# Edge-counting windows: a running pass number, one signal per group of four matmuls, and the group's four narrow comparisons as one operation behind the wide ones

**Profiler page.** How to read it: one execution, slowest core, us unless ns; L and a number is a source line. 1 busy time by engine, 2 the same in 40 slices (tenths; PEclk the granted TensorE clock), 3 DMA queues, 4 the chain that set the end, 5 groups by cost and what they waited for, 6 DMA issues and landing times.

```text
span 2475.8 us, 36703 instructions
## 1 busy us (share of the span) xinstructions
PE 1983.8 (80%) x13300; PEld 1520.2 (61%) x13300; DVE 1369.0 (55%) x2732; ACT 776.2 (31%) x1601; POOL 788.4 (32%) x719
## 2 busy tenths in 40 slices
PE   4968988899778988988976497577789999793991
PEld 3735655566557677677665476533678888683770
DVE  5487566766597577577277664712683124651111
ACT  2442222201565465364254443210330001220110
POOL 4550002100575366365343243410123401401002
PEclk9989999999889999999988799588799999885995
DMA  6210000021600000000100131278311200024554
GB/s 190 81 45 20 14 14 20 11 81 51 242 14 7 26 14 14 26 14 14 32 1 1 61 79 57 66 305 323 66 33 58 64 1 1 1 82 128 204 191 137
DMA packets 84320, 172.68 MB, mean 70 GB/s; under 512 B 20049, under 2 KB 50161, under 8 KB 80075
## 3 DMA queue, kind: packets, MB, share of 16 engines
q1 hardware_dynamic: 69211, 131.88, 15.8%
q0 software_dynamic: 12800, 32.85, 4.4%
q10 hardware_dynamic: 2160, 5.90, 0.6%
HBM read 134.61 MB, written 37.38 MB: 69 GB/s over the span
## 4 chain that ended last, share of the span: by engine, by line
PE 55%; DVE 23%; DMA 6%; issue 5%; ACT 5%; POOL 2%; SPq 2%; DVEq 1%; POOLq 0%; ACTq 0%
PE bank L636 13%; PE bank L638 13%; PE bank L637 13%; PE bank L632 9%; PE bank L721 3%; DVE WK L1624 3%; DVE WK L1811 3%; DVE WK L1817 2%; DVE R1t L1835 2%; DVE WK L1839 2%; DMA WK<-in_L_ffn_wo_dram 2%; DMA R1t<-scr_xm 2%; ACT WK L1217 2%; PE bank L665 2%; ACT WK L1209 2%
## 5 line engine op out<-in xcount | busy, mean ns | idle before, releaser
L1479 POOL TENSOR_TENSOR WK<-WK 125x250 f32<-125x250 f32 x225 | 167.6, 745 | 272.4 <-DVE WK L1817 258.5
L636 PE MATMUL bank<-WK 125*128 125x250 f16 x800 | 229.9, 287 | 9.1 <-issue 9.1
L637 PE MATMUL bank<-WK 125*128 125x250 f16 x800 | 228.1, 285 | 0.0
L638 PE MATMUL bank<-WK 125*128 125x250 f16 x800 | 227.3, 284 | 0.0
L1482 POOL TENSOR_TENSOR WK<-WK 125x1250 f16<-125x1250 f32 x50 | 143.1, 2863 | 67.4 <-ACT WK L1192 67.4
L1705 DVE TENSOR_SCALAR CTt<-CTt 125x125 f16 x416 | 124.7, 300 | 67.4 <-issue 36.7
L1706 DVE TENSOR_SCALAR R1t<-CTt,MISC 125x500 f16 x416 | 151.3, 364 | 0.0
L1811 DVE SCALAR_TENSOR_TENSOR WK<-WK,MISC 125x1250 f32<-125x1250 f32 x50 | 111.4, 2227 | 52.8 <-ACT WK L1209 52.8
L636 PE MATMUL bank<-CTt,RTt 128*125 128x384 f16 x360 | 120.4, 334 | 23.4 <-DVE RTt L1622 23.4
L721 PE MATMUL bank<-R1t,CTt 125*125 x416 | 106.3, 394 | 32.5 <-DVE R1t L1706 24.9
L1217 ACT ACTIVATE WK<-WK,MISC 125x250 f32<-125x250 f32 x250 | 103.9, 491 | 81.3 <-DVE WK L1811 81.3
(11 more groups left out here) (369 smaller groups left out, 5629.0 us busy)
## 6 DMA issues: line engine op xcount, KB each, us to landing
CTt<-in_L_ffn_W_dram POOLq DMA_DIRECT2D x16, 1152.0 KB, 10.0
WK<-in_L_ffn_wi_dram SPq DMA_DIRECT2D x12, 1152.0 KB, 10.9
WK<-in_L_ffn_wo_dram SPq DMA_DIRECT2D x12, 1152.0 KB, 13.8
R1t<-in_L_gnn_W_dram SPq DMA_DIRECT2D x64, 128.0 KB, 2.3
WK<-in_L_mix_W_qkv_dram SPq DMA_DIRECT2D x18, 384.0 KB, 3.7
scr_in<-CTt SPq DMA_DIRECT2D x1, 6912.0 KB, 29.2
WK<-in_L_mix_w_qkv_dram SPq DMA_DIRECT2D x18, 384.0 KB, 3.1
CTt<-in_L_gnn_W_dram SPq DMA_DIRECT2D x4, 1536.0 KB, 10.5
```

The source lines that it names most:

```text
L636: nc.tensor.matmul(o, lhsT[0], rhs[0], start=first, stop=False)
L637: nc.tensor.matmul(o, lhsT[0], rhs[1], start=False, stop=False)
L638: return nc.tensor.matmul(o, lhsT[1], rhs[0], start=False, stop=last)
L1479: do(g.tensor_tensor(S, U[0:TP, 0, :] if t == 1 else S, U[0:TP, t, :], ALU.add), sem("P_sums") if t == t0 + HT - 1 else None)
```

**Timings so far.**

- time, median of 3 (lowest to highest): 2477.42 us (2477.33 to 2477.48)
- the profiled execution: time, span: 2477.52 us, 2475.8 us
- busy share PE, DVE, ACT, POOL: 80%, 55%, 31%, 32%
- chain that ended last: PE, DVE, DMA, issue, ACT: 55%, 23%, 6%, 5%, 5%
- window matmuls (L721) on that chain: 3%
- window comparisons on VectorE: narrow (L1705), wide (L1706), busy: 124.7 us, 151.3 us

**Computes.**

```python
src = jax.random.randint(key2, (40000,), 0, 1250); dst = jax.random.randint(key3, (40000,), 0, 1250)
_o = jnp.argsort(dst, stable=True); src = src[_o]; dst = dst[_o]
...
e = leaky_relu(as_n[src] + ad_n[dst], 0.2)               # layer 0, per head, loops added
ex = exp(e - segment_max(e, dst)[dst])
alpha = ex / (segment_sum(ex, dst)[dst] + 1e-16)
out = segment_sum(alpha[:, :, None] * h[src], dst)
...
out = segment_sum(h[row] * norm[:, None], col) + b       # layer 1
```

**Patch.** Before, the table packs a window's two bounds and a base into one word, which each engine loads and unpacks with shifts and masks. Each half of a group (two columns) has its own wait and signal, and a column's narrow comparison stands before its wide one. Afterwards the passes (one group in one window) are numbered through from FIRST = 80. TensorE's loop runs over the pass numbers themselves, so that the loop variable is the value that it waits for; VectorE loads the two group bounds and a shift, and adds the shift. A group has one wait and one signal on each side. VectorE makes the four wide matrices first and then the four narrow ones in one TENSOR_TENSOR of 125 x 4 x 125 with both inputs broadcast; for that, the columns of places are stored group by group.

```diff
-BIAS = 2 * NG
+FIRST = NG
 RING = 4
@@ TensorE @@
-            close(mm(ps[0:1, 2 * NW:3 * NW], tab[:, 2:3], upper[0:NW, 0:NW], True, True))
-            pe.sem_inc(sem("onehots_used"), BIAS + 2 * RING)
+            close(mm(ps[0:1, 2 * NW:3 * NW + 1], tab[:, 2:3], upper[0:NW, 0:NW + 1], True, True))
+            pe.sem_inc(sem("onehots_used"), FIRST + RING - 1)
...
-                packed = pe.value_load(trow_i[0:1, w:w + 1], min_val=0, max_val=2 ** 31 - 1)
-                g0, g1, base = pe.snap(packed & 127), pe.snap((packed >> 7) & 127), pe.snap(packed >> 16)
+                n0 = pe.value_load(pass_i[0:1, w:w + 1], min_val=FIRST, max_val=FIRST + NG * NW)
+                n1 = pe.value_load(pass_i[0:1, w + 1:w + 2], min_val=FIRST, max_val=FIRST + NG * NW)
                 nc.tensor.matmul(ps[0:TP, 0:500], zero16[0:TP, 0:TP], iota16[0:TP, 0:500], start=True, stop=False)
-                with pe.Fori(g0, g1) as g:
-                    half0 = pe.snap(base + g * 2)
-                    slot = pe.snap(half0 & 7)
-                    for half in range(2):
-                        pe.wait_ge(sem("onehots_ready"), half0 + (half + 1))
-                        for q in range(2 * half, 2 * half + 2):
-                            ins = nc.tensor.matmul(ps[0:TP, 0:500], lo_ring[0:TP, bass.ds(slot * 252 + 126 * q, TP)],
-                                                   key_ring[0:TP, bass.ds(slot * 1000 + 500 * q, 500)], start=False, stop=False)
-                        ins.then_inc(sem("onehots_used"), 1)
+                with pe.Fori(n0, n1) as n:
+                    pe.wait_ge(sem("onehots_ready"), n)
+                    slot = pe.snap(n & (RING - 1))
+                    for q in range(4):
+                        ins = nc.tensor.matmul(ps[0:TP, 0:500], lo_ring[0:TP, bass.ds(slot * 504 + 126 * q, TP)],
+                                               key_ring[0:TP, bass.ds(slot * 2000 + 500 * q, 500)], start=False, stop=False)
+                    ins.then_inc(sem("onehots_used"), 1)
@@ VectorE: table @@
-                do(V.tensor_copy((key_cols, lo_cols)[a][0:TP, 0:320], bank("edgeT", a)[0:TP, 0:320]), freed("edgeT", a))
+                o = (key_cols[0:TP, 0:320], lo_cols[0:TP, 0:320].rearrange("p (g q) -> p q g", q=QG))[a]
+                ps = bank("edgeT", a)[0:TP, 0:320]
+                do(V.tensor_copy(o, ps.rearrange("p (q g) -> p q g", q=QG) if a else ps), freed("edgeT", a))
...
-            do(V.tensor_copy(trow_h[:, :, 0], ps[0:1, NW:2 * NW]))
-            do(V.tensor_scalar(trow[:, 0:NW], ps[0:1, 0:NW], -2.0, float(BIAS), ALU.mult, ALU.add))
-            do.settle()
-            do(V.scalar_tensor_tensor(trow_h[:, :, 1], ps[0:1, 2 * NW:3 * NW], 2.0, trow[:, 0:NW], ALU.mult, ALU.add), freed("tables"))
+            do(V.tensor_copy(from_i, ps[0:1, 0:NW]))
+            do(V.tensor_copy(upto_i, ps[0:1, NW:2 * NW]))
+            do(V.tensor_scalar(pass_i, ps[0:1, 2 * NW:3 * NW + 1], float(FIRST), None, ALU.add))
+            do(V.tensor_scalar(trow[:, 0:NW], ps[0:1, 0:NW], -1.0, float(FIRST), ALU.mult, ALU.add))
+            do.settle()
+            do(V.tensor_tensor(shift_i, ps[0:1, 2 * NW:3 * NW], trow[:, 0:NW], ALU.add), freed("tables"))
...
-            v.sem_inc(sem("onehots_ready"), BIAS)
+            v.sem_inc(sem("onehots_ready"), FIRST - 1)
@@ VectorE: window @@
-                packed = v.value_load(trow_i[0:1, w:w + 1], min_val=0, max_val=2 ** 31 - 1)
-                g0, g1, base = v.snap(packed & 127), v.snap((packed >> 7) & 127), v.snap(packed >> 16)
+                g0 = v.value_load(from_i[0:1, w:w + 1], min_val=0, max_val=NG - 1)
+                g1 = v.value_load(upto_i[0:1, w:w + 1], min_val=1, max_val=NG)
+                shift = v.value_load(shift_i[0:1, w:w + 1], min_val=1, max_val=FIRST + NG * NW)
                 with v.Fori(g0, g1) as g:
-                    half0 = v.snap(base + g * 2)
-                    slot = v.snap(half0 & 7)
-                    for half in range(2):
-                        v.wait_ge(sem("onehots_used"), half0 + (half + 1))
-                        for q in range(2 * half, 2 * half + 2):
-                            V.tensor_scalar(lo_ring[0:TP, bass.ds(slot * 252 + 126 * q, TP)], iota16[0:TP, 0:TP], lo_cols[0:TP, bass.ds(g + NG * q, 1)], None, ALU.is_equal)
-                            ins = V.tensor_scalar(key_ring[0:TP, bass.ds(slot * 1000 + 500 * q, 500)], iota16[0:TP, 0:500], key_cols[0:TP, bass.ds(g + NG * q, 1)],
-                                                  -float(WIN * T * w), ALU.subtract, ALU.is_equal)
-                        ins.then_inc(sem("onehots_ready"), 1)
+                    n = v.snap(g + shift)
+                    v.wait_ge(sem("onehots_used"), n)
+                    slot = v.snap(n & (RING - 1))
+                    for q in range(QG):
+                        V.tensor_scalar(key_ring[0:TP, bass.ds(slot * 2000 + 500 * q, 500)], iota16[0:TP, 0:500], key_cols[0:TP, bass.ds(g + NG * q, 1)],
+                                        -float(WIN * T * w), ALU.subtract, ALU.is_equal)
+                    V.tensor_tensor(lo_ring[0:TP, bass.ds(slot * 504, 504)].rearrange("p (q n) -> p q n", q=QG)[:, :, 0:TP],
+                                    iota16[0:TP, 0:TP].unsqueeze(1).to_broadcast([TP, QG, TP]),
+                                    lo_cols[0:TP, bass.ds(g * QG, QG)].unsqueeze(2).to_broadcast([TP, QG, TP]), ALU.is_equal).then_inc(sem("onehots_ready"), 1)
```

More of the change, by code:

```diff
@@ L204, in build @@
         key_cols = late[:, 512:880]
-        trow_i = late[0:1, 832:857].bitcast(I32)
-        trow_h = late[0:1, 832:857].bitcast(I16).rearrange("p (w two) -> p w two", two=2)
+        pass_i = late[0:1, 832:858].bitcast(I32)
+        from_i = late[0:1, 858:883].bitcast(I32)
+        upto_i = late[0:1, 883:908].bitcast(I32)
         bias_sel = late[:, 912:976].bitcast(F16)
@@ L220, in build @@
         big = small[:, 59:60]
+        shift_i = small[0:1, 1:26].bitcast(I32)
         rd2 = misc(2)
@@ L1683, in _ @@
             do.settle()
-            do(V.scalar_tensor_tensor(tab[:, 1:2], tab[:, 1:2], 128.0, tab[:, 0:1], ALU.mult, ALU.add), sem("window_cols"))
+            do(V.tensor_copy(tab[:, 6:7], tab[:, 4:5]), sem("window_cols"))
             filled(v, "tables")
             ps = bank("tables")
-            do(V.tensor_copy(trow_h[:, :, 0], ps[0:1, NW:2 * NW]))
-            do(V.tensor_scalar(trow[:, 0:NW], ps[0:1, 0:NW], -2.0, float(BIAS), ALU.mult, ALU.add))
+            do(V.tensor_copy(from_i, ps[0:1, 0:NW]))
```

**Outcome.** New time over old: 0.9958, so close to no change.

| | before | changed |
|---|---|---|
| time, median of 8 (lowest to highest) | 2477.38 us (2475.89 to 2482.94) | 2468.12 us (2457.16 to 2473.76) |
| ratio, 95% interval | | 0.9958 (0.9939 to 0.9976) |
| span of the profiled execution | 2475.8 us | 2464.5 us |

A forecast was written before the change was run, and what follows sets the result against it. The prediction took TensorE as the bound most of the time in the 25 edge-counting windows, VectorE setting the end in some. Its terms, 5 + 6 - 5 + 1 = 7 us saved, led to 2470 us, range 2456 to 2480.

The forecast's parts named there:

- VectorE's group: Edge-counting windows on VectorE: a group falls from about 2.28 to 1.82 us, 0.48 less, with 0.78 us still separating groups.
- The prediction's sum: 5 us VectorE, 6 us TensorE gaps, minus 5 us half-group starts lost, 1 us first window: 7 us saved.
- the other two terms: 5 us lost because TensorE cannot start on half a group, and 1 us gained in the first window.
- TensorE's gap: Issue gap of 0.60 us between TensorE's groups: 0.1 to 0.2 us less each, 6 us for about 40 gaps.
- Where it shows: TensorE's gaps shrink where its sequencer isn't ahead; VectorE sets the end in several windows behind key-value products and the projection's.
- VectorE's 50 us: VectorE's saving over 104 groups, mostly under TensorE's work; some ten groups' worth, 5 us, credited to the path.
- The price of whole-group signals: TensorE waiting for VectorE: two more matmuls, about 0.5 us, behind the last signal in some ten windows, 5 us lost.
- The head with three loads: Strongest way to slower: three register loads lengthen each window's head about 0.4 us, nothing saved on TensorE; 2487 us; slower 0.11.
- The first window: First edge-counting window, where VectorE sets the end: shorter lead and fewer interrupted groups give about 1 us.

**Why the prediction came out near the time, with other parts than it said.**

The prediction gave 2470 us; the kernel took 2468.12, 0.42% less than before. The main cause is TensorE's instruction issue in the windows, and the second is VectorE's shorter group. The stretch from the first window to the last went from 482.85 to 468.81 us, 14.0 less. In it the 25 windows themselves went from 143.2 to 127.5 us, 15.7 less, and the work between them from 339.6 to 341.3. Doing each part alone tells the causes apart, by the kind of window:

| windows, us | behind the key-value product and in the projection (13) | in the q and k products (12) | all 25 |
|---|---|---|---|
| kernel before | 75.4 | 67.8 | 143.2 |
| TensorE's loop numbered; VectorE's old pairs and half-group signals in the numbered loop | 65.9 | 67.5 | 133.4 |
| VectorE's new form, TensorE's old loop | 78.1 | 62.2 | 140.3 |
| changed kernel | 65.5 | 62.0 | 127.5 |

TensorE's numbered loop brings 9.5 us in the first kind and next to nothing in the second; VectorE's new form brings 5.6 us in the second and nothing in the first (2.7 us more). In the second row VectorE's group was 1.93 us and not the 2.28 of before, but the windows of the first kind owe nothing to that: a group of 1.63 us, in the third row, didn't shorten them. The stretches of the two, 473.15 and 477.16 us, are 9.7 and 5.7 below that of the kernel before.

The prediction's sum was 5 + 6 - 5 + 1 = 7 us. In the windows it was about 5.8 + 9.9, with nothing to be seen of the other two terms. The stretch gave 14.0 us, twice the sum. The medians differ by 9.3: in the profiles the first window began 1.9 us later, and what lies outside the windows varied by microseconds. That 2470 lay within 2 us of the measured time is in part luck.

- **TensorE's gap, mis-sized.** The prediction allowed 0.1 to 0.2 us from each gap of 0.60 us where TensorE's sequencer isn't ahead, 6 us in all. The gap went to about 0.25 us, a cut of 0.35, and the group's period from 1.64 to 1.31. This part is worth 9.5 us in the windows. It removes two fused register operations per group (63 to 191 ns each) and makes the value that is waited for the loop variable itself. With one wait per group but the pass number still computed the period was 1.50 us. A second wait on the bare loop variable left it at 1.29. So it is the arithmetic ahead of a wait that costs, not the count of waits. (Where VectorE's groups came fast enough the windows followed the same order: 127.5 us, 130.1 with the pass number computed, 140.3 with the doubled count and two waits.)
- **Where it shows.** The prediction said that TensorE's gaps close in windows where its sequencer isn't ahead, and this is so: the six windows behind the key-value product went from 44.1 to 38.4 us, the seven in the projection from 31.3 to 27.1. With TensorE's old loop both went back (45.6 and 32.5), though VectorE's groups were as short as in the changed kernel. So the prediction was wrong to say that VectorE sets the end in several of the windows behind the key-value product and in those of the projection: for nearly all of them TensorE's own issue did. In the projection TensorE issued twelve matmuls without a gap and then ran out of lead before the fourth group; with the numbered loop the lead lasts for all sixteen.
- **VectorE's group, the size too small and the reason wrong.** The prediction had 1.82 us for the new group: the joint comparison hides the turn of the loop, which still takes 0.78 us from the last comparison's start. The group took 1.63 us, which is just the engine's own time (four times 0.26 and 0.59). And with the joint comparison placed first it was 1.63 us again, in a stretch of 469.21 us. So the 0.78 us was no fixed turn behind the last comparison. It was what remained of a group whose instructions the queue took longer to issue than the engine to execute. The turns of the loop on VectorE's queue show it: the branch of four groups in a row, in the kernel before, in the changed one, and in the one with the old pairs put back into the changed loop (the last two times are the first and the last of the four):

```profile
L1699 DVEq COMPARE_BRANCH  x4: 50/56/56, 406.2 to 413.1; - x4
L1704 DVEq COMPARE_BRANCH  x4: 50/56/56, 401.1 to 405.4; - x4
L1704 DVEq COMPARE_BRANCH  x4: 50/56/69, 410.4 to 416.2; - x4
```

  A turn of the queue is 2.28 us before, 1.43 after and 1.93 with the old pairs in the changed loop. The engine's own time for a group is 1.68 us with the old pairs (four times 0.26 and 0.16) and 1.63 with the new form. The group took the larger of the two each time: 2.28, 1.63 and, in most windows, 1.93 (in some both the queue's turn and the group were 2.15 to 2.2). So of the 0.65 us, 0.35 came with the loop's fewer waits and lighter registers, and the rest with the joint comparison. Before, VectorE's queue executed ten fused register operations per group, most of them 93 ns; after, seven, for five comparisons instead of eight. With the old pairs in the changed loop it was ten again, but the loop's own were one of 47 ns and not two of 140 (median). The view of the loop's line and of the comparisons' lines, first before, then changed:

```profile
L1699 DVEq FUSED_REGOPS  x208: 79/140/231, 122.7 to 604.4; - x104
L1705 DVEq FUSED_REGOPS  x416: 93/93/117, 123.0 to 604.0; - x139
L1706 DVEq FUSED_REGOPS  x416: 93/93/105, 123.3 to 604.2; - x139
```

```profile
L1704 DVEq FUSED_REGOPS  x104: 47/47/47, 125.7 to 588.7; - x104
L1709 DVEq FUSED_REGOPS  x416: 93/93/123, 125.9 to 589.4; - x139
L1711 DVEq FUSED_REGOPS  x208: 53/73/93, 126.7 to 589.7; - x104
```

  No run changed the comparisons and left the loop's registers as they were before. The Trainium skill, "Perfetto Trace Analysis", section "DVE / Act Engine Instruction", says that the sequencer is free for the next instruction once it has pushed one into the wait queue. The trace agrees: in the kernel before, the loop's branch is on the queue at 378.11 us and the next turn's first register operation at 378.30, while the comparison that began at 378.08 runs on to 378.43.
- **How much of VectorE's 50 us is on the path: the size right, the place not.** The prediction credited 5 us. VectorE's new form with TensorE's old loop took 5.6 us from the windows in the q and k products and nothing from those where the prediction had VectorE set the end.
- **The price of whole-group signals: right as a mechanism, wrong as a term of this sum.** The prediction took 5 us off for them. With the old, slow pairs they cost 5.5 us in the windows: 138.9 us with whole-group signals and 133.4 with half-group ones. The stretches differ by 10.4 (483.54 and 473.15); the other 4.9 us lie between the windows, where the work is the same. With the short group no such loss shows: the k products' windows took 3.60 us each in four of six cases, at which TensorE has no gap. The short group with half-group signals was not tried. So the two parts of the change need each other in one direction. VectorE's old comparisons under the rest of the change gave 2482.2 us, no faster than before (ratio 1.0005, 0.9991 to 1.002).
- **The head with three loads: under-sized, and nearly harmless.** The way to a slower kernel that the prediction named was a head 0.4 us longer. It grew by 1.0 us, from 0.90 to 1.88 us idle on VectorE. With one packed load it was 0.83 again, the windows took 3.9 us less, 1.6 of them in one window that was as short with three loads and the joint comparison first, and the stretch 468.18 us, 0.6 less. Of 25 times 1.0 us, all but 2 to 4 us lie under TensorE's work.
- **The first window: no gain.** The prediction had 1 us. The window took 19.04 us before and 19.18 after. VectorE's comparisons stand still there while GpSimd runs five long operations; VectorE's timeline and then GpSimd's, both of the changed kernel:

```profile
126.19 11.00 DVE L1709 TENSOR_SCALAR R1t<-CTt,MISC 125x500 f16 x4 [2.27 <-issue]
137.11 3.90 DVE L1711 TENSOR_TENSOR CTt<-CTt 125x500 f16 x1
140.94 1.12 DVE L1709 TENSOR_SCALAR R1t<-CTt,MISC 125x500 f16 x4
```

```profile
123.27 17.21 POOL L1425 TENSOR_TENSOR WK<-CTt,WK 128x1536 f32<-128x1536 f32 x5 [3.31 <-ACT WK L1124]
```

  Four wide comparisons take 11.00 us there instead of 1.12, and the joint one 3.90 instead of 0.67, until GpSimd has ended at 140.5 us. The Trainium skill, "GPSIMD Engine Reference", section "Key points", says that GpSimd shares its SBUF interfaces with VectorE and contends with VectorE's instructions in a two-port mode or with two SBUF inputs. The trace agrees for the joint comparison, with its two SBUF inputs. The wide ones, with one, were held up too; which mode they run in, the trace doesn't show. TensorE had its first half group at 135.5 us before and its first whole group at 141.4 after, and the window ended no sooner; the granted clock in it was 0.64 in both.

What stays open: the changed profile enters the first window 1.9 us later than that of the kernel before, and the six other kernels 0.4 to 2.4 us later. ScalarE's wait for the first qkv weights was 13.0 us instead of 12.1, but what moves it wasn't tested. The part behind the last window, which no edit touched, took 1862 to 1874 us in the profiles, so whole times differ by some microseconds for reasons outside the windows. The stretch is finer and the windows' own sum finer still, but each is of one execution, and single windows differ: the one behind the fifth key-value product took 7.01 us in the changed kernel and 5.44 with the joint comparison first. There VectorE's four wide comparisons took up to 2.33 us instead of 1.12 while GpSimd ran.

**What to carry to other kernels.**

In a loop with run-time bounds, count registers before elements: make the loop variable the very value that the semaphore wait needs, and prepare everything else in a table outside. One joint operation for four narrow ones paid although it holds the engine about as long: the queue, at 1.43 us a turn, then keeps up with the engine. Where it sits in the group made no difference. Before merging signals, ask whether the consumer overtakes the producer: half signals were worth 5.5 us in the windows with a slow producer, and with a fast one whole signals left no loss to be seen. And when two kernels are compared over a stretch, look at the granted clock in the parts that nobody changed.

**What the runs showed of the hardware that was not expected.**

- Register arithmetic ahead of a wait on TensorE's queue costs 0.19 us per group for one addition (two fused register operations with a median of 86 ns in the trace) and 0.34 us for the doubled count with a second wait; a second wait on the plain loop variable cost nothing (period 1.29 us against 1.31).
- A register load at the head of a window on VectorE costs 0.62 us: in the changed kernel the three begin on its queue at 397.87, 398.50 and 399.12 us. Two more loads, less the unpacking, made 1.0 us.
- The joint comparison, 125 x 4 x 125 with both inputs broadcast, holds VectorE for 0.59 us, close to four narrow ones of 0.16 each; what it saves is time on the queue, whose turn was 1.93 us with the four narrow ones in the changed loop and 1.43 with the joint one.
- The same work between two windows took 21.19 us at a granted clock of 1.00, 23.01 at 0.93 and 24.25 at 0.86.
